# The second batch of transposes back of a branch moved from behind one chunk's up-products to the head of the next chunk

## The diff under test

One entry of the table is changed: `yT1` goes from place 1 of the eighth chunk after the branch's first (behind its up-products, ahead of the down-products) to place 0 of the ninth (ahead of its up-products).

```diff
-         ("yT0", 8, 0), ("add0", 8, 0), ("yT1", 8, 1), ("add1", 9, 0), ("r2", 9, 2), ("newton2", 9, 2), ("norm2", 10, 1),
+         ("yT0", 8, 0), ("add0", 8, 0), ("yT1", 9, 0), ("add1", 9, 0), ("r2", 9, 2), ("newton2", 9, 2), ("norm2", 10, 1),
```

## The program it belongs to

```python
x = x + tanh(g_xattn[0]) * wkv(L0_w, L0_u, layernorm(x), ctx_2048)      # exponentially decayed averages over time
x = x + tanh(g_ffn[0])   * ffn0(layernorm(x), W1, W2, W3)               # silu(x W1) * (x W3), Hadamard transform, W2
x = x + tanh(g_xattn[1]) * wkv(exp(time_decay), time_first, layernorm(x), ctx_2048)
x = x + tanh(g_ffn[1])   * moe(layernorm(x), gate_w, w1, w2, w3)        # 8 experts, the top 2 of each token
```

## The kernel as it stood

| what | value |
|---|---|
| median of the timed runs | 1419.4 us |
| the timed runs | 1414.12, 1419.4, 1424.12 us |
| the profiled execution: time, span | 1425.31 us, 1422.5 us |
| mean granted clock of TensorE | 0.951 of full speed |
| PE busy | 1230.7 us, 87% |
| DVE busy | 728.5 us, 51% |
| ACT busy | 472.1 us, 33% |
| POOL busy | 216.1 us, 15% |

### Profiler output for the unedited kernel

How to read it: one execution, slowest core, us unless ns; L and a number is a source line. 1 busy time by engine, 2 the same in 40 slices (tenths; PEclk the granted TensorE clock), 3 DMA queues, 4 the chain that set the end, 5 groups by cost and what they waited for, 6 DMA issues and landing times. The chain is left out here.

```text
span 1422.5 us, 18562 instructions
## 1 busy us (share of the span) xinstructions
PE 1230.7 (87%) x5738; PEld 577.4 (41%) x5739; DVE 728.5 (51%) x1196; ACT 472.1 (33%) x618; POOL 216.1 (15%) x233
## 2 busy tenths in 40 slices
PE   1278889899998999989617779999999999989995
PEld 0033344444454444545203434444444444434442
DVE  7865886978769788696673512111221221212211
ACT  2335556465564654655332101111111111111110
POOL 0000000000000300003210341311231222322222
PEclk9999999999999999999858889999999999999998
DMA  6032486694954978539879367799999999994343
GB/s 264 30 118 83 148 279 186 206 282 135 325 162 145 194 179 281 193 133 273 215 187 264 70 114 195 147 162 148 186 187 160 192 136 180 165 192 87 74 77 58
DMA packets 241007, 242.35 MB, mean 170 GB/s; under 512 B 149824, under 2 KB 154176, under 8 KB 237824
## 3 DMA queue, kind: packets, MB, share of 16 engines
q1 hardware_dynamic: 100944, 168.54, 40.5%
q10 hardware_dynamic: 127200, 50.87, 23.4%
q0 software_dynamic: 12800, 22.15, 8.2%
HBM read 138.71 MB, written 69.65 MB: 146 GB/s over the span
## 5 line engine op out<-in xcount | busy, mean ns | idle before, releaser
L1380 PE MATMUL PS<-weights,xs 128*128 x1728 | 382.7, 382 | 11.3 <-DMA xs<-X 4.7
L1244 PE MATMUL PS<-xs,weights 128*128 128x512 f16 x1536 | 353.2, 387 | 13.2 <-DVE sg L1021 5.3
L1380 PEld LDWEIGHTS PS<-weights,xs 128*128 128x128 f16 x1728 | 170.1, 98 | 219.0 <-issue 18.5
L1244 PEld LDWEIGHTS PS<-xs,weights 128*128 128x128 f16 x1536 | 151.7, 100 | 202.7 <-issue 13.4
L1141 DVE SCALAR_TENSOR_TENSOR A<-A,PS 128x1024 f32<-128x1024 f32 x36 | 44.0, 1221 | 309.9 <-PE PS L1380 243.3
L1256 PE MATMUL PS<-weights,hs 128*128 128x512 f16 x768 | 184.1, 392 | 0.0
L760 ACT ACTIVATE A<-PS 128x1024 f32<-128x1024 f32 x36 | 36.9, 1024 | 354.0 <-issue 178.2
L1256 PEld LDWEIGHTS PS<-weights,hs 128*128 128x128 f16 x768 | 76.9, 101 | 91.5 <-issue 10.6
L1012 DVE SCALAR_TENSOR_TENSOR halves<-raw,halves 128x512 f16<-128x512 f32 x138 | 91.8, 687 | 41.7 <-ACT halves L582 41.4
L1152 DVE TENSOR_SCALAR V<-PS,outl 128x512 f32<-128x512 f32 x36 | 27.0, 751 | 155.9 <-PE PS L1394 106.6
L445 POOL TENSOR_SCALAR rt<-mv 128x4 f32<-128x4 f32 x16 | 3.7, 229 | 656.0 <-DVE mv L815 656.0
(11 more groups left out here) (184 smaller groups left out, 1210.7 us busy)
## 6 DMA issues: line engine op xcount, KB each, us to landing
weights<-e SPq DMA_DIRECT2D x96, 512.0 KB, 5.8
raw<-ew SPq DMA_DIRECT2D x138, 256.0 KB, 4.1
e<-halves SPq DMA_DIRECT2D x138, 256.0 KB, 3.8
X<-ew SPq DMA_DIRECT2D x54, 256.0 KB, 4.3
e<-X SPq DMA_DIRECT2D x54, 256.0 KB, 3.8
V<-ctx_cm ACTq DMA_DIRECT2D x7, 1024.0 KB, 6.5
X<-w ACTq DMA_DIRECT2D x4, 1024.0 KB, 5.2
out<-X ACTq DMA_DIRECT2D x4, 1024.0 KB, 9.8
```

The source lines that it names most:

```text
L1244: ins = te.matmul(bank(bk), wj[:, j, w, a, c * P:(c + 1) * P], xs[:, g % 2, b, c, :], start=(k == 0 and c == 0), stop=(k == 2 and c == C - 1))
L1380: ins = te.matmul(bank(n), xTt[k][:, b, c, :], weights_of(off, 2 * I // NT * c + n, a), start=(c == 0 and m == 0), stop=(c == C - 1 and m ...
```

## Expected

VectorE was taken to set the pace in the chunks. The six stretches' gains, 1.64 + 1.08 + 0.83 + 2.73 + 2.6 + 1.6 = 10.5 us, taken from the 1419.4 us median, gave 1409 us, range 1399 to 1418.

## Timing with the edit

Run time went down by 0.51%.

The changed kernel took 1414.94 us (median of 20 runs, 1407.02 to 1423.29), the kernel before 1421.51 us beside it (20 runs, 1414.12 to 1429.94). The ratio is 0.9949, with a 95% interval of 0.9932 to 0.9967: about 7.3 us faster, or 0.5%. That is within 1%, as forecast, and inside the range; the forecast of 1409 was 12.5 us under a median of 1421.5, so the gain itself came out at 7.3 where 10.5 had been added up.

A forecast was written before the change was run, and what follows sets the result against it.

The forecast's parts named there:

- VectorE sets the pace: In the dense feed-forward chunks, an earlier TensorE helps only where VectorE waits for it; 10.5 us in all.
- The rival in which TensorE's whole lead counts: At all six places VectorE's and ScalarE's work moves forward with TensorE: 22.4 us gained, 1397 us; chance 0.13.
- the slower one: TensorE waits for B banks, making up-products cold, 1.7 us longer each; eight where VectorE has no slack give 1422.5; chance 0.04.
- The move itself: At the six places the down-products run inside TensorE's gap before `yT1`, so the next up-products start 2.6 us earlier.
- the clock at the places: Slow down-products at four of six places mostly disappear with shorter gaps, raising TensorE's lead there to up to 4.3 us.
- The residual gaps: TensorE's remaining waits for `add0` before `yT1` at the six places, about 4 us in total instead of 19.4.
- Stretches 1 and 4: Chunks from near 189 and 455 us to the next place: gains of 1.64 and 2.73 us from VectorE's waits.
- stretch 2: Chunks from near 277 us to the next place: gain 1.08 us, VectorE's only wait there.
- Stretches 3 and 5: From near 362 us, gain 0.83, limited by `norm2` before `xT0`; from near 542 us, 2.6 without the clock's share.
- Stretch 6: Last chunks, from near 636 us, with the DMA engines full from 660 to 670: gain 1.6 us, bounds 0 and 3.0.
- The second rival: Gain given back to VectorE and DMA engines; only 3.2 us arrives, at stretches 1 and 4; 1416 us; chance 0.18.
- Handed on 1:1: At the end of the chunk stage, the whole 10.5 us passes on to the expert weight loads and everything behind.

The follow-up runs named there:

- scatters held until 61: GpSimd's group 1 list scatters wait until 61 chunks' down-products are done: 1420.45 us on the kernel before, 1407.37 us on the changed kernel.
- row and hold: Three weight units moved from chunks 61 and 62 to 58 and 59, scatters held until 61: kernel before 1412.84 us, changed kernel 1405.36 us.
- before again: The kernel before, unedited, in a second profiled execution: 1420.87 us.
- after again: The changed kernel, unedited, in a second profiled execution: 1411.07 us.
- The unlucky profile: The first profiled execution of the changed kernel, no further edit: 1422.79 us.
- hold until 63: The changed kernel with the same list scatters held until 63 chunks' down-products are done: 1417.97 us, ratio 0.9962 to the kernel before.

## Looking back

### Why the prediction was right, and where its sum was off

| | without the change | with it | apart |
|---|---|---|---|
| kernel as it is | 1 | 0.9949 | 7.3 us |
| a quarter of each unit load | 0.9965 | 0.9875 | 12.8 us |
| scatters held until 61 | 1.0006 | 0.9909 | 13.8 us |
| row and hold | 0.9954 | 0.9872 | 11.6 us |

Apart is the difference of the two ratios times 1420 us. By their intervals it is uncertain by 6 to 8 us in each of the last three rows, so that taken this way none of them alone excludes 7.3. Their mean, 12.7, has some 4 us to each side, and the 7.3 has 2.4: the difference is just clear of both together. The surest pair is that of the quarter loads: laid directly against each other, on one chip, its 6 and 12 runs are 12.4 us apart, with 3.1 to each side.

**VectorE sets the pace: right.** The change took 15.6 us of waiting from TensorE in front of `yT1`, and up to 4.3 us of lead at a place, and in the time there are 7.3 us. The rival in which TensorE's whole lead counts (22.4 us) is out in all four rows. So is the slower one: no new up-products of 7 us stood behind a wait of TensorE for VectorE, since the waits that came (6.8 us in 8, at most 1.3) are short and the up-products that hold them took 5.34 besides, but for those from 148 us on, which were slow in before as well (7.1 and 7.2).

**The move itself and the clock at the places: right.** The residual gaps were forecast at 1.7, 0.7, 0.3, 0.6, 0 and 0.6 us and measured at 1.72, 0 (with 0.83 ahead of the down-products), 0.88, 0.60, 0 and 0.60. All six runs of down-products take 2.75 us.

**Stretches 1 and 4: right; 2 a little small.** Forecast 1.64, 2.73 and 1.08; measured in the two profiles of after 1.7 and 1.7, 3.0 and 3.0 (chunk 31 to 41), and for stretch 2 1.6 and 2.1. I had counted only VectorE's direct waits; ScalarE's waits for the up-products at L673 fell too, from 51.9 to 21.0 us in the whole span, and VectorE waits for ScalarE. But before again lost 1.7 up to the end of this stretch with no change at all, with slow down-products at its head (4.06 us, above), so a difference of 0.5 to 1.0 says little. This is also a term that the sum did not have: the change spares such losses where they occur, and how many there are differs by execution.

**Stretches 3 and 5: the sum right, a term missing.** `xT0` on TensorE was held by `norm2` on ScalarE, as forecast. These are after's rows for the earlier trace rows:

```profile
369.31 0.63 ACT L582 ACTIVATE halves<-raw 128x512 f16<-128x512 f32 x1 [5.43 <-DMA raw<-ew]
...
376.83 1.07 PE L1213 MATMUL PS<-idn,A 128*128 128x128 f32 x8 [0.83 <-ACT A L624]
```

Less the 0.23 that the run had already, the unit came 3.6 us earlier than in before, where 3.3 of lead had been won until there, and `xT0` 4.4 us earlier, 1.1 on top of the 3.3 where 0.83 was forecast. Behind it lie the gate logits. With 1.7 us for each of their steps taken out, stretch 3 gave -2.1 + 1.7 = -0.4 us in after and 2.6 - 1.7 = 0.9 in after again (forecast 0.83), stretch 5 gave 0.5 + 1.7 = 2.2 and 4.1 - 1.7 = 2.4 (forecast 2.6). The term that was missing is the clock behind the gate logits, worth 3.3 to 3.4 us one way or the other in these two executions. The prediction looked at the clock only at the six places.

**Stretch 6: the mechanism named, its size wrong.** "A DMA backlog keeps only the lead that its loads had when it began. I take 1.6; the bounds are 0 and 3.0." To chunk 60 the stretch gave 3.0 us in both profiles, and between 60 and 63 the backlog took 6.3 and 5.2. So the step that failed is the term of 1.6 with its lower bound of 0: it measured -2.2 and -3.3 us (3.0 less 5.2 and 6.3). A backlog can take back what earlier stretches had won. I had taken its length as given. In the first pair it grew, from 3.22 us in one wait to 9.08; in the second pair the same wait was 6.49 and 6.26. As I read it, more loads fell into the low rate when the chunks came earlier; that part is argued, not measured. The second rival of the prediction (given back, 3.2 us left) had this mechanism, but put it also at stretch 3, where it does not act. The truth lies between the forecast and this rival: the 7.3 us are 11 to 13 won to chunk 60 (7.7 + 3.4 = 11.1 and 16.4 - 3.3 = 13.1 in the two profiles) less 5 to 6 given back. Stretches 2 and 6 had won some 2 us more than forecast until then, which made up for part of it. That the forecast came within 3 us is to that extent luck: a term that was 4 to 5 us too high met others that were too low.

**Handed on 1:1: right for the plain change, as far as shown.** After again led by 11.2 us at chunk 63 and its first batch started 11.3 us earlier than in before (741.30 against 752.58). The unlucky profile led by 1.4 and started 0.3 earlier. It is no rule: with the hold until 61, 20.5 us of lead became 12.8, and with the hold until 63, 20.2 became 5.4. Spans behind that vary by some us between executions of the same code.

**What stays open.** Why the stretch of gate logits takes 8.7, 10.35 or 12.0 us was not settled; both kernels show the steps, and that the change makes the long one more frequent is what the counts suggest, and they are few. And the hold until 61 gave nothing without the change but 0.4% with it (0.9909 against 0.9949, with overlapping intervals); that the backlog hardly binds without the lead does not explain it, since the held kernel without the change won 4.6 us between chunks 61 and 63 in its profile. Where these went in the time is open, within intervals of some 4 us. Nor was the part of the scatters in the 9.08 us of that one load measured apart from the bytes ahead of it.

### What to carry to other kernels

When an engine's gap is filled, the gain is what the pacing engine waited for, stretch by stretch, its waits by way of a third engine included; take a wait for a DMA as fixed only after looking at what issues that DMA. Then look for the first place downstream where a queue is full: it can take back more than its own stretch's gain (here 6.3 of 7.7 us in one execution and 5.2 of 16.4 in another), and making room there (other traffic later, fewer loads per chunk) took the kernel from 7 to 18 us faster than before, where room alone, without the change, brought 6.5. A transfer that is only put off may be paid for further on, so read the start of the next stage too. Where a stretch takes different lengths from execution to execution, one pair of profiles measures that and not the change: profile the same code twice.

### What the hardware showed that was not expected

- Beside 8 scatters with entries of 8 bytes the 16 DMA engines at a full share moved 163 and 146 GB/s in the two windows from 660 to 680 us (after; 208 and 157 in before), where they moved 301 and 341 in the windows around them; the first scatter was issued at 649.30 (655.96 in before). Issued 19 us later, 16 of them then, they took the low rate with them (216, then 119 GB/s). Behind 16 of them issued later still, twelve weight loads took 41.82 us instead of 25.85.
- Behind 32 small fp32 matmuls with 8 columns (gate logits), with TensorE busy for 12.27 of 13.00 us, the granted clock was 0.74 in the window around them, and in another execution 24 up-products in the same place ran at full clock (5.34 us, not 7.75). The stretch took 8.7, 10.35 or 12.0 us.
- A gap of 3.27 us ahead of `yT1` left the next down-products warm at 2.75 us, while a wait of 2.02 us in the same trace was followed by up-products of 7.04, and in before again the same gap of 3.27 us by down-products of 4.06: the length of a gap alone did not tell.
